# Two relational graph layers of one kernel, joined in one program with their tile-wise follow-up work

**Profiler page.** How to read it: one execution, slowest core, us unless ns; L and a number is a source line. 1 busy time by engine, 2 the same in 40 slices (tenths; PEclk the granted TensorE clock), 3 DMA queues, 4 the chain that set the end, 5 groups by cost and what they waited for, 6 DMA issues and landing times. The chain is left out here.

```text
span 2733.5 us, 33485 instructions
## 1 busy us (share of the span) xinstructions
PE 1993.5 (73%) x11713; PEld 1101.0 (40%) x11713; DVE 1307.5 (48%) x2954; ACT 665.6 (24%) x1313; POOL 1489.8 (55%) x1528
## 2 busy tenths in 40 slices
PE   7755454445545545439899999959999998379997
PEld 3411111111212111127455555635655554257775
DVE  6466666666666666652222222231222221457775
ACT  4244444445444444433100000000000000300000
POOL 4277777777777777730466666726666665000000
PEclk8856565656555656569999999989999999589998
DMA  5445555545555555553445444366444435220000
GB/s 179 175 136 170 164 160 155 158 153 168 159 172 153 163 160 170 171 199 134 154 147 168 145 161 145 70 136 224 150 159 140 165 121 35 78 91 1 1 2 25
DMA packets 183011, 370.17 MB, mean 135 GB/s; under 512 B 38440, under 2 KB 118934, under 8 KB 174518
## 3 DMA queue, kind: packets, MB, share of 16 engines
q1 hardware_dynamic: 132488, 265.38, 27.1%
q0 software_dynamic: 48704, 101.21, 16.5%
q10 hardware_dynamic: 1646, 1.39, 0.2%
HBM read 232.54 MB, written 135.28 MB: 135 GB/s over the span
## 5 line engine op out<-in xcount | busy, mean ns | idle before, releaser
L925 POOL DMA_INDIRECT arena<-table_rel,key_rel x784 | 792.3, 1011 | 277.8 <-issue 233.1
L1603 POOL DMA_INDIRECT arena<-table_cut,src_at x648 | 623.9, 963 | 479.9 <-issue 183.8
L1053 PE MATMUL ps_out<-arena 128*128 128x400 f16 x1024 | 379.8, 509 | 441.9 <-DVE arena L959 399.7
L1097 ACT ACTIVATE arena<-ps_out 128x800 fp8e4<-128x800 f32 x512 | 400.1, 835 | 440.5 <-PE ps_out L1053 440.3
L943 DVE SCALAR_TENSOR_TENSOR arena<-arena,keep_max 128x128 f32<-128x128 f32 x784 | 275.2, 351 | 336.8 <-DMA arena<-table_rel,key_rel 323.2
L1740 PE MATMUL ps_out<-arena,cut 128*128 128x512 fp8e4 x1600 | 352.5, 381 | 2.2 <-DMA arena<-adjacency 1.2
L1740 PE MATMUL ps_out<-arena,Z 128*128 128x512 fp8e4 x1600 | 352.9, 381 | 0.0
L1053 PEld LDWEIGHTS ps_out<-arena 128*128 128x128 f16 x1024 | 85.4, 117 | 659.7 <-DVE arena L959 412.7
L959 DVE TENSOR_TENSOR arena<-iota,arena 128x1072 f16<-128x1072 f16 (+1 forms) x384 | 271.5, 707 | 0.0
L1297 PE MATMUL ps_out<-arena,cut 128*128 128x384 fp8e4 (+1 forms) x1500 | 210.6, 303 | 65.8 <-PEq L116 40.7
L1683 ACT ACTIVATE tT<-ps_t 128x128 f32<-128x128 f32 x50 | 13.9, 278 | 933.7 <-PE ps_t L1691 933.7
(11 more groups left out here) (315 smaller groups left out, 1845.1 us busy)
## 6 DMA issues: line engine op xcount, KB each, us to landing
arena<-adjacency SPq DMA_DIRECT2D x64, 1600.0 KB, 7.0
adjacency<-arena SPq DMA_DIRECT2D x160, 320.0 KB
running_rows<-arena SPq DMA_DIRECT2D x392, 128.0 KB, 2.0
arena<-adjacency_plain SPq DMA_DIRECT2D x50, 400.0 KB, 8.4
table_rel<-arena SPq DMA_DIRECT2D x25, 512.0 KB, 2.6
arena<-table_rel,key_rel POOLq DMA_INDIRECT x784, 2.9
arena<-table_cut,src_at POOLq DMA_INDIRECT x648
adjacency_plain<-adj SPq DMA_DIRECT2D x50, 128.0 KB, 2.7
```

Of the source, the lines that this page charges most:

```text
L925: e.indirect_dma_start(message(t), None, table, bass.IndirectOffsetOnAxis(key[:, t:t + 1], 0)).then_inc(s_msg[t % both], 16)
L1053: last = e.matmul(g.ps_out[:, u % 2, x * 512:x * 512 + KW], g.hot_low[:, q % 2, k, :, x], g.hot_spot[:, b % 2, k, :, x], start=True, stop= ...
L1097: e.activation(g.half[h % 2].rearrange("p (a w x) -> p a w x", a=NT, x=R * WIN)[:, :, at:at + 2, :], g.ps_out[:, u % 2, 0:1024].rearrange( ...
L1603: e.indirect_dma_start(g.picked[:, w % 2 * BLOCKS + k, :, :].rearrange("p a f -> p (a f)"), None, g.table_cut, bass.IndirectOffsetOnAxis(g ...
```

**Timings so far.**

| What | us |
|---|---|
| Median of 3 runs (lowest to highest) | 2731.35 (2729.49 to 2735.36) |
| The profiled execution | 2735.36 |
| Its span, first to last instruction | 2733.5 |
| PE busy in the span | 1993.5 (73%) |
| DVE busy | 1307.5 (48%) |
| POOL busy | 1489.8 (55%) |
| ACT busy | 665.6 (24%) |

**Task.**

```python
def _rel_conv(h, W, loop_w, b, src, dst, etype, relu):
    h_rel = jnp.einsum('ni,rio->rno', h, W)
    msg = h_rel[etype, src]
    agg = jax.ops.segment_sum(msg, dst, num_segments=h.shape[0])
    out = agg + h @ loop_w + b
    return jax.nn.relu(out) if relu else out
...
h = jnp.maximum(_layernorm(x, axis=-1), 0.0)
h = _rel_conv(h, W1, loop_w1, b1, src, dst, etype, relu=True)    # relational layer one
x = x + _rel_conv(h, W2, loop_w2, b2, src, dst, etype, relu=False)  # relational layer two
h = jnp.maximum(_layernorm(x, axis=-1), 0.0)
# fourth layer: h = h @ W_in + b_in, then four times
#   t = h @ Wc[i]; agg = segment_sum(t[src] * norm) + bc[i]; h = layernorm(h + relu(agg)) * ln_g[i] + ln_b[i]
# out = x + h
```

**Change tried.** Both relational layers become one block, `relational_layers`, in which an index `y` runs over the layers and every engine goes from the first to the second without leaving the block.

- In layer one DVE does four instructions per finished tile: bias, relu and the two halves for layer two (`first_out`). ACT stores each tile's halves into a second table, `table_next`, and POOL waits for all 25 of these stores before it gathers for layer two. PE's first half product of layer two takes the pieces in the order in which the tiles were finished, and waits for each.
- The scale of layer two and that of the first graph layer are no longer taken from the rows. They come from bounds on the weights, the degree and the bias, worked out at the start of layer one (`statistics`, `bounds`, `spread`); `spread` does the scales of the graph layers too.
- In layer two each tile is at once summed with x, normalised (DVE and ACT), turned on PE (`again`), copied by ACT (`keep`), multiplied by W_in (`enter`) and cut into halves by DVE. These steps trail by one and two tiles (`second_out(i)` does the sum of tile i, the norm of tile i - 1 and the cut of tile i - 2).
- SP loads the adjacency of both layers in one run, and 20 pieces of `adjacency_plain` into the slots as the last five half products of layer two free them. In `graph_layers` SP loads two parameters and the last five pieces; PE and DVE wait for the parameters, PE's rounds for their pieces.
- The blocks 2, 3 and 5 of the list above, `cut_rows` and the cuts at the start of `graph_layers` are gone.

```diff
+def graph_layers(g, a, out, s_plain):
...
-    s_ld = [g.sem(f"gload{k}") for k in range(TROUNDS)]
+    s_par, s_last = g.sem("gparams"), g.sem("glastplain")
+    params = [(g.w9[:, 0:4 * D].rearrange("k (i o) -> k i o", o=D), a["L3_gnn_Wc"].rearrange("i k o -> k i o")),
+              (g.w9[:, 4 * D:8 * D], row(a["L3_gnn_bc"].rearrange("i o -> (i o)")))]
...
-            load_adjacency(g, e, s_ld)
+            for part in params:
+                e.dma_start(*part).then_inc(s_par, 16)
+            for k in range(NT - TILES, NT):
+                e.dma_start(g.slot(k, NT * P, U8), g.adjacency1[k]).then_inc(s_last, 16)
...
         def _(e):
-            def split(x, i, scale, wait):
...
-            for i in range(TROUNDS):
-                split(0, i, g.dsc[:, 0, :], first)
-                e.wait_ge(m.s_cut, i + 1)
-
+            e.wait_ge(s_par, 16 * len(params))
...
-            for i in range(EARLY_ROUNDS, TROUNDS):
-                e.wait_ge(s_ld[i], 16 * TILES)
-                e.sem_inc(m.s_go, 1)
-
+            e.wait_ge(s_par, 16 * len(params))
...
-                    m.tensor(e, i, cuts[x], g.w9[:, n * D:(n + 1) * D], base=n, parts_of=parts_of)
+                    if n == 0 and i < TROUNDS - 1:
+                        e.wait_ge(s_plain[i], 64)
+                        e.wait_ge(s_plain[i + 1], 64)
+                    elif n == 0:
+                        e.wait_ge(s_last, 16 * TILES)
+                    m.tensor(e, i, cuts[x], g.w9[:, n * D:(n + 1) * D], base=n, parts_of=parts_of if n else None)
...
-def relational_multiply(g, out, scale, cut, given=None, params=()):
-
...
-            e.sem_inc(s_pass, 1)
             e.wait_ge(s_row, 16 * TROUNDS)
-            for w in range(GATHERED):
...
+            for y in range(2):
+                if y:
+                    e.wait_ge(s_row1, 16 * NT)
...
             for part in params:
                 e.dma_start(*part).then_inc(s_par, 16)
-            if not given:
-                for r in range(TROUNDS):
-                    e.wait_ge(s_c, 2 * (r + 1))
-                    store_cut(g, e, cut, r, s_row)
-            for m in range(loaded, HALVES):
-                if m >= TILES:
-                    e.wait_ge(s_mm, m - TILES + 1)
-                e.dma_start(*load_half(g, m % TILES, m)).then_inc(s_ld[m % TILES], 16)
-            e.wait_ge(s_row, 16 * TROUNDS)
+            for mt in range(loaded, 2 * HALVES):
+                if mt == HALVES + TILES - 1:
+                    e.wait_ge(s_o, NT)
+                    for part in params1:
+                        e.dma_start(*part).then_inc(s_par1, 16)
+                if mt >= TILES:
+                    e.wait_ge(s_mm, mt - TILES + 1)
+                e.dma_start(*load_half(g, mt % TILES, mt % HALVES)).then_inc(s_ld[mt % TILES], 16)
+            for mt in range(2 * HALVES - TILES, 2 * HALVES):
+                e.wait_ge(s_mm, mt + 1)
+                for k in range(4 * (mt % TILES), 4 * (mt % TILES) + 4):
+                    e.dma_start(g.slot(k, NT * P, U8), g.adjacency1[k]).then_inc(s_plain[mt % TILES], 16)
...
+            def first_out(n):
...
-                e.tensor_tensor(out[:, n, :], g.ps_out[:, i % 2, 512:512 + D], g.bias9[:, R * D:W9],
-                                ALU.add).then_inc(s_o, 1)
...
+                e.tensor_tensor(g.H[:, n, :], bank(i)[:, 0:D], bias, ALU.add).then_inc(s_o, 1)
+                e.wait_ge(s_o, i + 1)
+                step(e.tensor_scalar(g.H[:, n, :], g.H[:, n, :], 0.0, None, ALU.max))
+                step(e.tensor_scalar(g.cut[:, n, 0, :], g.H[:, n, :], g.unit[:, 0:1], None, ALU.mult))
+                e.scalar_tensor_tensor(g.cut[:, n, 1, :], g.H[:, n, :], g.unit[:, 0:1], g.cut[:, n, 0, :],
+                                       ALU.mult, ALU.subtract).then_inc(s_ready, 1)
+
+            def second_out(i):
+                if i < NT:
+                    n = order[i]
+                    e.wait_ge(s_p, NT + i + 1)
+                    e.tensor_tensor(g.X[:, n, :], bank(NT + i)[:, 0:D], g.X[:, n, :], ALU.add).then_inc(s_o, 1)
+                    e.wait_ge(s_o, NT + i + 1)
+                    step(e.tensor_tensor(g.X[:, n, :], g.X[:, n, :], bias, ALU.add))
+                    step(e.tensor_reduce(g.mean[:, n:n + 1], g.X[:, n, :], AX.X, ALU.add))
+                    e.tensor_scalar(g.mean[:, n:n + 1], g.mean[:, n:n + 1], -1.0 / D, None, ALU.mult).then_inc(s_m, 1)
+                if 0 <= i - 1 < NT:
+                    n = order[i - 1]
+                    one = slice(n, n + 1)
+                    e.wait_ge(s_q, i)
+                    e.tensor_scalar(g.var[:, one], g.var[:, one], 1.0 / D, 1e-5, ALU.mult, ALU.add).then_inc(s_v, 1)
+                    e.wait_ge(s_d, i)
+                    step(e.reciprocal(g.inv_dev[:, one], g.dev[:, one]))
+                    e.tensor_tensor(shift[:, one], g.mean[:, one], g.inv_dev[:, one], ALU.mult).then_inc(s_i, 1)
+                if 0 <= i - 2 < NT:
+                    n = order[i - 2]
+                    e.wait_ge(s_pw, i - 1)
+                    e.tensor_tensor(g.H[:, n, :], bank(NT + i + 1)[:, 2 * D:3 * D], b_in, ALU.add).then_inc(s_o2, 1)
+                    e.wait_ge(s_o2, i - 1)
+                    step(e.tensor_scalar(g.zcut[:, n, 0, :], g.H[:, n, :], g.dsc[:, 0, n:n + 1], None, ALU.mult))
+                    step(e.scalar_tensor_tensor(g.zcut[:, n, 1, :], g.H[:, n, :], g.dsc[:, 0, n:n + 1], g.zcut[:, n, 0, :],
+                                                ALU.mult, ALU.subtract))
+
+            def tile(y, n):
+                if y:
+                    second_out(job[n])
+                else:
+                    first_out(n)
...
+            def statistics():
+                e.wait_ge(s_par, 16 * len(params))
+                step(e.tensor_reduce(g.stat[:, 0:1], g.w9[:, :], AX.X, ALU.max, apply_absolute_value=True))
+                step(e.tensor_reduce(g.stat[:, 1:2], g.degree[:, :], AX.X, ALU.max))
+                e.tensor_reduce(g.stat[:, 2:3], w_in, AX.X, ALU.max, apply_absolute_value=True).then_inc(s_stat, 1)
...
+                step(e.tensor_copy(g.scale[:, 0:1], line[:, 1:2]))
...
+            def normalise(i):
+                n = order[i]
+                one = slice(n, n + 1)
+                e.wait_ge(s_m, i + 1)
+                e.activation(hn, g.X[:, n, :], ACT.Square, bias=g.mean[:, one], accum_out=g.var[:, one]).then_inc(s_q, 1)
+                e.wait_ge(s_v, i + 1)
+                e.activation(g.dev[:, one], g.var[:, one], ACT.Sqrt).then_inc(s_d, 1)
+                e.wait_ge(s_i, i + 1)
+                e.wait_ge(s_q, i + 1)
+                e.activation(hn, g.X[:, n, :], ACT.Relu, bias=shift[:, one], scale=g.inv_dev[:, one]).then_inc(s_hn, 1)
+
+            def keep(i):
+                e.wait_ge(s_T2, i + 1)
+                if i:
+                    e.wait_ge(s_pw, i)
+                e.activation(turned, bank(NT + i + 1)[:, D:2 * D], ACT.Copy).then_inc(s_hT2, 1)
+
...
+                if 2 <= i < NT + 2:
+                    n = order[i - 2]
+                    e.wait_ge(s_ready, i - 1)
+                    e.dma_start(g.table_next[n * P:(n + 1) * P, :], g.cut[:, n, :, :].rearrange("p a f -> p (a f)")).then_inc(s_row1, 16)
+                if i - 3 >= NT:
+                    keep(i - 3 - NT)
+                if NT <= i - 2 < 2 * NT:
+                    normalise(i - 2 - NT)
...
+            def tile(y, n):
+                i = y * NT + job[n]
+                if i + 1 < 2 * NT:
                     turn(i + 1)
...
+                if y:
+                    again(job[n])
                 if i >= 2:
                     e.wait_ge(s_o, i - 1)
+                if y and job[n] >= 3:
+                    e.wait_ge(s_o2, job[n] - 2)
...
+                if y:
+                    enter(job[n])
...
+            def again(i):
+                if i >= 2:
+                    e.wait_ge(s_hn, i - 1)
+                    e.wait_ge(s_o, NT + min(i, NT))
+                    e.transpose(bank(NT + i + 1)[:, D:2 * D], hn, g.ident[:, :]).then_inc(s_T2, 1)
+
+            def enter(i):
+                if i >= 2:
+                    e.wait_ge(s_hT2, i - 1)
+                    e.matmul(bank(NT + i + 1)[:, 2 * D:3 * D], turned, w_in, start=True, stop=True).then_inc(s_pw, 1)
...
+                for x, a in enumerate(order if y and m == 0 else range(NT)):
+                    if y and m == 0:
+                        e.wait_ge(s_ready, x + 1)
...
+            for i in range(NT, NT + 2):
+                again(i)
+                enter(i)
+    return s_plain
...
-        relational_multiply(g, g.H, (1024.0, 1.0 / (1024.0 * COUNT)), g.zcut, given, relational_params(g, a, 1))
-        vector_stage(g, lambda e, step: step(e.tensor_scalar(g.H[:, :, :], g.H[:, :, :], 0.0, None, ALU.max)))
-        g.recycle()
-        find_scale(g, g.H, sync=early(g, relational_params(g, a, 2)))
-        relational_multiply(g, g.Z, (g.unit[:, 0:1], g.unit[:, 1:2]), g.cut)
```

(10 more changed lines are left out.)

339 lines of the change are left out of this document (170 added, 169 removed).

**Forecast.** PE was taken to set the pace from 1310 us on. Saved 20.7 + 74.6 = 95.3, less costs 7.6 + 2 + 1 + 12 = 22.6, net 73 off the 2731.35 median: 2658 us, range 2638 to 2690.

**Effect.** The kernel now needs 2.8% less time.

The changed kernel takes 2654.49 us (median of 4 runs, 2652.58 to 2655.61) where the kernel before takes 2730.42 (4 runs, 2727.19 to 2735.36): a ratio of 0.972, 95% interval 0.9703 to 0.9737. The forecast was 2658.0, the range 2638 to 2690. In the two profiled executions the spans are 2650.7 and 2733.5 us, 82.8 us apart. That is 7 us more than the medians say, since the profiled execution of the kernel before is its longest, as the prediction noted, and that of the changed kernel its shortest.

The account below looks back on a forecast made before the run.

Parts of the forecast that it names:

- Seam one: Between the two relational layers: PE's 31.7 us gap, less the 10.95 us product, was to go, saving 20.7 us.
- Seam two: From layer two's last tile to the first graph matmul: 87.1 us was to become 12.5, saving 74.6.
- The tail: Steps left after layer two's last tile (norm, transpose, projection, last DVE instructions): 7.5 us with overlaps.
- What is late next: After layer two's tail, the new block's layer weights and bias row load; the second lands 3.9 us after issue.
- PE's work per tile: Each layer-two tile gains a transpose (0.11) and a projection (0.22) on PE: 7.6 us over 23 tiles.
- Pairs: Three pairs of layer-two tiles with only one gathered unit between them: PE waits 0.7 us each, 2 us.
- The scale and the first turn: Ahead of the first turn, a root on ACT, three small transposes and a product for the scale: 1 us.
- The collision: Adjacency loads meet the last two units' gathers at both seams: three loads at 4 us each, 12 us.
- a share of 0.95 leaves no room to hide it: Reason for pricing each load among the last units' gathers at 4 us: the DMA engines were taken as full.
- The chain in front of every tile: Rival: layer two's DVE and ACT steps hold up PE at each of 23 tiles, 92 us, 2750; chance 0.06.
- The unbridged seam: Rival: layer two's first product waits for all tiles or gathers start late; 20.7 us stay, 2679; chance 0.10.
- The heavier collision: Rival: the empty units' 34 us double at both seams, 66 us in place of 12, 2712; chance 0.08.

Follow-up runs that it names:

- the spread padding: The changed kernel with its 352 padded edges given sources 0, 8, 16, ... instead of node 0: 2630.65 us, ratio 0.9644; same edit in the kernel before: 2710.20 us.

**Why the prediction was right, and where it was not.**

- **Seam one, 20.7 saved: right.** Measured 21.0. The piecewise wait does little of it (1.44 us); how the rest divides between the work under layer one's tiles, the scale known beforehand and the missing block border no run shows.
- **Seam two, 87.1 to 12.5: right.** Measured 12.9. The tail was put at 7.5 us; the last DVE instruction ends at 2321.38, 7.7 us after the last tile. What is late next was named rightly too: bc, issued only in the new block.
- **PE's work per tile, 7.6: right.** In the changed kernel a tile starts its turn, its second transpose and its products 0.11 us apart, and the projection, two matmul records, takes 0.22 from start to start:

```profile
2273.19 0.27 PE L1785 MATMUL ps_t<-ident,tin 128*128 128x128 f32 x1
2273.30 0.27 PE L1820 MATMUL ps_out<-ident,CS 128*128 128x128 f32 x1
2273.41 1.95 PE L1811 MATMUL ps_out<-w,CS 128*128 128x128 f32 x16
...
2275.42 0.39 PE L1825 MATMUL ps_out<-tH 128*128 128x128 f32 x2
2275.64 0.62 PE L1835 MATMUL ps_out<-arena 128*128 128x256 f16 x4
```

- **Pairs, 2 us: right.** Three waits of 0.54, 1.6 in all, at exactly the three pairs; four extra reduces a tile show on each of the three in full.
- **The scale and the first turn, 1 us: small as forecast.** The first turn of layer one waits 10.96 us where it waited 10.62.
- **The collision, 12 us: the mis-sized term.** The step that failed is "a share of 0.95 leaves no room to hide it". In layer two PE waits 17.8 us on the units where it waited 17.6 before, so against the kernel before the change costs 0.2 us there, not 8. In layer one it is 16.8 in place of 16.1, 0.7 more and not 4; the last unit stalls 7.59, where 10.67 plus 4 was forecast. The engines were held by gathers that read one row over and over, as the spread padding shows, and that left room: beside them the load itself was late, landing after 11.8 us in place of 7.0. The prediction also counted one load at seam one, where four are issued among layer one's last gathers, and looked for a collision only at the one row. The load behind half product 29 meets ordinary gathers, and there the unit waits 4.28 us in place of 0.23, about the 4 priced for a load. It is hardly seen in the total, because PE then comes later to the last unit and waits 3.1 less there. Once the rows are spread in both kernels it is seen: the change then costs 2.5 us on the units of layer one and 1.8 on those of layer two. The Trainium skill, DMA: Bandwidth & Descriptors, section Queues, rings and completion order, has the engines go round robin between their queues; the prediction read it as bearing out a load's full own time. No run here shows in what order the engines serve their queues; beside the one row the gathers lost less than that time.
- **Not in the sum:** the last tile of layer two. It ran at the lower level of the granted clock, 3.60 us for its 16 matmuls, where it took 2.05 before. A window of the changed kernel within this tile:

```profile
2310.00:2313.00 3.00, 3.00 (x16) 3.00 (x16) 0.00 (x0) 0.66 (x3) 0.00 (x0) 0.50 0.02 5
```

PE had been idle for 11.06 us in front of the last unit, and the granted clock stands at 0.50 (1.2 GHz) still in the tile behind it. The length of the stall does not decide this: in the kernel before the tile took 2.05 behind a stall of 10.70, with four reduces 1.96 behind 11.33; with the early plain loads in the kernel before it took 3.78 behind 10.07, with the spread padding 3.62 behind only 3.28. So no run shows that these 1.6 us are a cost of the change. The account of layer two, 12.1 us, is thus 7.6 for the tiles, 1.6 for the pairs, 0.2 for the units and 1.6 for this one; 1.1 us are not assigned.
- **The total.** By its own terms the prediction gave 73 us for the profiled execution, and the profiles differ by 82.8: 10 more, about the 11 us by which the collision was priced too high. The medians differ by 75.9 and 78.3 in the two measurements. That the forecast of 2658 came within 3.5 us of the first median is thus in part luck: the 73 us were taken off a median, while the profiled pair that the terms were read from lies 7 us further apart than the medians do.
- **The rivals.** The chain in front of every tile fell to the two kernels with longer chains: 20 of 25 tiles cover 3.9 us more, and the cover ends at 8 to 12 us, near the one half product of the rival's condition. The unbridged seam fell to the 150 matmuls without a gap; the first gathered unit behind them starts at 1841.45 us without a wait. The heavier collision fell to the 0.7 and 0.2 us above.

What stays open: whether the unit at 1757 us would run without its 4.28 us of waiting if the load beside it came later, as no run moves that load; what keeps the clock low in the last tile; and why the two kernels without plain loads in layer two differ in what those loads are worth (2.9 and 4.7 us), where traces of one set of loads differ by up to 1.2.

**What to carry to other kernels.**

Where the engine that sets the pace stands still between two stages, price the gap as stage-wide passes, loads and block borders, and ask whether one tile's part of them fits under the matmuls that follow; here chains of 3 us fit everywhere but at three pairs and the end. A DMA share near 1 at few GB/s is a sign to look at the addresses before it is taken for work: padding that points at one row cost more here than all the narrow instructions of the change. After a bridge is built, read what the first instruction behind it now waits for: a load that only waits for a block border can move up.

**What the runs showed of the hardware.**

- Gathers that read one row over and over held the DMA engines at a share of 0.89 to 0.95 and moved 39 GB/s; the same gathers with different rows needed 0.18 at 52 GB/s. That is POOL's pace: 128 rows of 512 bytes every 1.26 us are 52 GB/s, an estimate from these rows.
- Beside gathers of one row the DMA engines moved 201 to 321 GB/s with a load, at a share that the profile shows as 1.13 and 1.14; a load of 1600 KB then landed after 11.8 us, and after 7.0 with the rows spread.
- Beside gathers of different rows a load of 1600 KB landed after 6.8 us, and the unit that the gathers serve waited 4.28 us in place of 0.23.
- A DVE reduce over 784 columns took 0.967 us, the DVE steps of a tile on 128 columns up to 0.35: six times the columns in under three times the time.
